# Order of weight rounding, layer norm steps, PSUM banks of the second sweep and SBUF alignment in a Mamba2 + MLP + FFN kernel

### What is the reference?

```python
h   = x + mamba2(rmsnorm(x, ln1_w), ...)             # 4 heads of 128, state 128, chunks of 128 tokens
mlp = silu(h2 @ gate_w.T) * (h2 @ up_w.T) @ down_w.T # h2 = rmsnorm(h, ln2_w), inner width 1792
x   = layernorm(x + h + mlp)
y   = (silu(x @ W_gate.T) * (x @ W_up.T)) @ W_down.T # inner width 1376
out = layernorm(x + y)
```

### Which lines change?

ScalarE's rounding of the weights two units ahead moves from between a unit's first copy and its silus to behind the silus; GpSimd's low half follows one unit later in its queue. The rounding for a next phase's first two units now always stands in the second sweep. The second sweep uses the set of banks in which the pairs were transposed, and waits for those pairs. The pairs and the loads and stores of the residual and result move to later steps. The layer norm's small operations are put singly between a unit's operations. The weight ring and the split activations start on multiples of 512 bytes, and `a_lo` moves beside `a_hi`.

```diff
-        first.append(last[-1])
+        first.append(1 - last[-1])
+def sweep_banks(ph, s):
+    return 1 - LAST_SET[ph] if s == 0 else LAST_SET[ph]
 def pair_steps(ph):
-    return (2, 5, 8, 11) if FS[ph] == F_MLP else (1, 3, 5, 7)
+    return (3, 6, 9, 12) if FS[ph] == F_MLP else (2, 4, 6, 8)
-    ring_at = place[0] = (place[0] + 63) // 64 * 64
+    ring_at = place[0] = (place[0] + 511) // 512 * 512
-    a_lo = [sb(f"a_lo{i}", [HALF], F32R) for i in range(STEP_BUFS)]
     prod = [sb(f"prod{i}", [2, HALF]) for i in range(2)]
+    place[0] = (place[0] + 511) // 512 * 512
     a_hi = [sb(f"a_hi{i}", [HALF], F32R) for i in range(STEP_BUFS)]
+    a_lo = [sb(f"a_lo{i}", [HALF], F32R) for i in range(STEP_BUFS)]
 # SyncE: stores of y and loads of the residual
-                    if ph and f == 4:
+                    store_act(g)
+                    if ph and f == F - 2:
                         for c in range(CPF):
                             store_y(ph - 1, 1, c)
-                    store_act(g)
-                    if f == 5:
-                        for c in range(CPF):
-                            load_res(ph, 0, c)
-                    if f == F - 4 and ph < NPH - 1:
+                    if f == F - 2 and ph < NPH - 1:
                         load_pair(ph + 1, 0)
...
+                        if s == 0 and f == 4:
+                            for c in range(CPF):
+                                load_res(ph, 0, c)
-                                if f == pair_steps(ph)[j]:
+                                if f == pair_steps(ph)[j] + 2:
-                        if s == 1 and f == 5:
+                        if s == 1 and f == 9:
                             for c in range(CPF):
                                 store_y(ph, 0, c)
 # TensorE: unit, down_step
+                if u == 0 and ph:
+                    pe.wait_ge(res_ready, CPF * (2 * ph - 1))
...
+                    elif f == 0 and ph < NPH - 1:
+                        pe.wait_ge(hf0_lo, PAIRS * (ph + 2))
+                        pe.wait_ge(hfx_lo, PAIRS * (ph + 2))
                     elif f == 0:
-                        pe.wait_ge(res_ready, CPF * 2 * ph + c + 1)
-                    psum = bank[UNIT_BANKS[1 - LAST_SET[ph]][c]]
+                        pe.wait_ge((silu0_done, u2_ready, prod0_ready, prod1_ready)[c], UNITS)
+                    psum = bank[UNIT_BANKS[sweep_banks(ph, s)][c]]
 # ScalarE: unit
                 nc.scalar.activation(u2[g % 2][:], b1[:], ACT.Copy).then_inc(p1_copied, 1)
-                if u and u + 2 < F:
-                    high_of_weights(g + 2)
-                if u == 0 and ph:
-                    for v in range(2):
-                        if last_down(ph - 1, v) + 5 >= FS[ph - 1]:
-                            high_of_weights(g + v)
...
                 nc.scalar.activation(b4[:], b4[:], ACT.Silu).then_inc(silu1_done, 1)
-                if u == 0 and ph:
+                if u + 2 < F and (u or ph):
                     high_of_weights(g + 2)
                 if u >= F - 3:
                     for f in range(F):
...
-                    if s == 1 and f == last_down(ph, v) + 5:
+                    if s == 1 and f == min(last_down(ph, v) + 5, F - 1):
                         high_of_weights(U0[ph] + F + v)
 # GpSimd: unit
-                if u + 2 < F:
-                    low_of_weights(g + 2)
+                if 0 < u < F - 1 and (u > 1 or ph):
+                    low_of_weights(g + 1)
+                if ph == 0 and u == 0:
+                    low_of_weights(2)
 # VectorE: layer norm, single steps
                 V.tensor_tensor(b4[:], b4[:], u2[i][:], ALU.add).then_inc(gate1_ready, 1)
+                meanwhile(1)
                 dve.wait_ge(silu1_done, g + 1)
...
-                meanwhile(1)
+                meanwhile(2)
...
-                            norm.part(2 * f + k)
+                            if k == 0 and f < 2:
+                                norm.stats(2 * f)
+                                norm.stats(2 * f + 1)
+                            elif k == 0 and f < F - 3:
+                                norm.small()
+                                norm.small()
+                            elif k == 0 and f < F - 1:
+                                norm.apply(2 * (f - F + 3))
+                                norm.apply(2 * (f - F + 3) + 1)
+                            elif k == 1 and f >= 2:
+                                norm.small()
...
-                        if s == 1:
-                            for k in (2 * f, 2 * f + 1):
-                                norm.part(k)
+                        if s == 1 and f < 2:
+                            norm.stats(2 * f)
+                            norm.stats(2 * f + 1)
+                        elif s == 1 and f < 7:
+                            for _ in range(4):
+                                norm.small()
+                        elif s == 1 and f < 9:
+                            norm.apply(2 * (f - 7))
+                            norm.apply(2 * (f - 7) + 1)
```

More of the change, by code:

```diff
@@ L75 @@
 LN_STEPS = CPF + 8 + 3 * NEWTON
+LN_SMALL = LN_STEPS - CPF
 PAR_CONVW = 0
@@ L1382, in add_results @@
                     dve.wait_ge(res_in[c], 16 * (n + 1))
-                    V.tensor_tensor(res[c][:], bank[UNIT_BANKS[1 - LAST_SET[ph]][c]][:], res[c][:],
+                    V.tensor_tensor(res[c][:], bank[UNIT_BANKS[sweep_banks(ph, s)][c]][:], res[c][:],
                                     ALU.add).then_inc(res_ready, 1)
@@ L1391, in __init__, with stats @@
                     self.root = None
+                    self.k = 0
                 def base(self, k):
                     return LN_STEPS * self.n + k
[L1396 to L1401, removed]
+                def stats(self, c):
+                    dve.wait_ge(res_ready, CPF * self.n + c + 1)
+                    V.bn_stats(f_stats[:, c, :], res[c][:]).then_inc(ln_step, 1)
@@ L1402, in moments, with small @@
+                def small(self):
+                    k = self.k
+                    if k >= LN_SMALL:
+                        return
+                    self.k += 1
                     n, base = CPF, self.base
                     even, odd = f_stats[:, :, 1], f_stats[:, :, 4]
-                    dve.wait_ge(ln_step, base(n))
-                    V.tensor_tensor(f_mean[:], even, odd, ALU.add).then_inc(ln_step, 1)
-                    V.tensor_tensor(f_dif[:], even, odd, ALU.subtract).then_inc(ln_step, 1)
@@ L1407, in moments @@
[L1407 to L1418, removed]
@@ L1420, in newton @@
-                def newton(self, steps):
-                    for _ in range(steps):
+                    if k == 0:
+                        dve.wait_ge(ln_step, base(n))
+                        V.tensor_tensor(f_mean[:], even, odd, ALU.add).then_inc(ln_step, 1)
+                    elif k == 1:
+                        V.tensor_tensor(f_dif[:], even, odd, ALU.subtract).then_inc(ln_step, 1)
+                    elif k == 2:
+                        V.tensor_tensor(f_m2[:], f_stats[:, :, 2], f_stats[:, :, 5], ALU.add).then_inc(ln_step, 1)
+                    elif k == 3:
+                        dve.wait_ge(ln_step, base(n + 2))
+                        V.scalar_tensor_tensor(out=f_tmp[:], in0=f_dif[:], scalar=0.25, in1=f_dif[:],
+                                               op0=ALU.mult, op1=ALU.mult).then_inc(ln_step, 1)
+                    elif k == 4:
+                        dve.wait_ge(ln_step, base(n + 1))
+                        V.tensor_scalar(f_mean[:], f_mean[:], 0.5, None, ALU.mult).then_inc(ln_step, 1)
+                    elif k == 5:
+                        dve.wait_ge(ln_step, base(n + 4))
+                        V.scalar_tensor_tensor(out=f_var[:], in0=f_m2[:], scalar=1.0 / DM, in1=f_tmp[:],
+                                               op0=ALU.mult, op1=ALU.add).then_inc(ln_step, 1)
+                    elif k == 6:
+                        dve.wait_ge(ln_step, base(n + 6))
+                        V.tensor_scalar(f_var[:], f_var[:], EPS, None, ALU.add).then_inc(ln_step, 1)
+                        self.root = InverseRoot(ln_step, base, f_var[:], f_rstd[:], f_tmp[:], n + 7)
+                    else:
@@ L1422, in newton, with apply @@
                         self.root.step()
-                def apply(self, chunks):
+                def apply(self, c):
                     assert self.root.rest() == LN_STEPS
[L1426 to L1438, removed]
+                    V.tensor_scalar(res[c][:], res[c][:], f_mean[:, c:c + 1], f_rstd[:, c:c + 1], ALU.subtract,
+                                    ALU.mult).then_inc(y_ready, 1)
@@ L1555, in meanwhile @@
                         if norm is not None:
-                            norm.part(2 * f + k)
-                        if ph == 0 and f == 0 and k == 1:
+                            if k == 0 and f < 2:
[9 more added lines that the diff above has]
+                                norm.small()
```

(19 more changed lines are left out.)

### What did one profiled run look like?

The page is one execution under the profiler, slowest core; times in us unless marked ns, Lnnn a source line. Parts: engine busy times, 40 slices in busy tenths (PEclk is TensorE's granted clock), DMA queues, the critical chain, the costliest instruction groups (busy, mean ns, idle before and its releaser), DMA issues.

```text
span 1179.4 us, 15422 instructions
## 1 busy us (share of the span) xinstructions
PE 1062.8 (90%) x5074; PEld 865.0 (73%) x5074; DVE 766.0 (65%) x1401; ACT 468.3 (40%) x785; POOL 669.7 (57%) x633
## 2 busy tenths in 40 slices
PE   5798988888747999989999999999999999999996
PEld 4676767676635778867887887778788778788784
DVE  6888878888864465478467555764754684764554
ACT  4555655555433233443233344422333432334320
POOL 6453546377743687653368875616777534887400
PEclk9898999999877999999999999999999999999998
DMA  4202021203020243642514436542345524244633
GB/s 180 90 28 72 28 71 44 71 27 108 27 89 36 104 161 115 219 160 81 188 54 143 152 117 212 180 152 98 106 151 187 200 89 170 72 145 164 200 103 111
DMA packets 68038, 138.83 MB, mean 118 GB/s; under 512 B 7680, under 2 KB 14080, under 8 KB 67840
## 3 DMA queue, kind: packets, MB, share of 16 engines
q1 hardware_dynamic: 67968, 137.95, 34.6%
HBM read 94.93 MB, written 42.99 MB: 117 GB/s over the span
## 4 chain that ended last, share of the span: by engine, by line
PE 61%; DVE 19%; issue 8%; POOL 6%; ACT 4%; DMA 1%; DVEq 0%; SPq 0%; ACTq 0%; POOLq 0%
PE bank L741 32%; PE bank L799 7%; PE bank L800 7%; PE bank L801 7%; DVE acc L1243 5%; POOL slot_lo L1607 3%; PE bank L599 1%; PE bank L601 1%; PE bank L600 1%; ACT slot_hi L966 1%; DVE y_lo_b L1280 1%; PE bank L610 1%; DVE a_lo L1374 1%; POOL hf_lo L1626 1%; PE bank L733 1%
## 5 line engine op out<-in xcount | busy, mean ns | idle before, releaser
L1607 POOL TENSOR_TENSOR slot_lo<-slot_raw,slot_hi 128x448 fp32r<-128x448 f32 x200 | 228.3, 1173 | 128.5 <-ACT slot_hi L966 128.5
L741 PE MATMUL bank<-hf_hi,slot_hi 128*128 128x512 f32 x700 | 276.6, 395 | 19.0 <-DVE hf_lo L1367 9.7
L741 PE MATMUL bank<-hf_hi,slot_lo 128*128 128x512 f32 x700 | 275.4, 393 | 0.0
L741 PE MATMUL bank<-hf_lo,slot_hi 128*128 128x512 f32 x700 | 275.2, 393 | 0.0
L741 PEld LDWEIGHTS bank<-hf_hi,slot_hi 128*128 128x128 f32 x700 | 133.3, 190 | 50.9 <-issue 10.1
L799 PE MATMUL bank<-dn_hi,a_hi 128*128 128x512 f32 x400 | 161.1, 403 | 7.7 <-DVE a_lo L1374 4.5
L1374 DVE TENSOR_TENSOR a_lo<-araw,a_hi 128x512 fp32r<-128x512 f32 x100 | 101.9, 1028 | 90.1 <-ACT a_hi L1018 89.8
L800 PE MATMUL bank<-dn_lo,a_hi 128*128 128x512 f32 x400 | 158.8, 397 | 0.0
L801 PE MATMUL bank<-dn_hi,a_lo 128*128 128x512 f32 x400 | 158.8, 397 | 0.0
L741 PEld LDWEIGHTS bank<-hf_hi,slot_lo 128*128 128x128 f32 x700 | 133.0, 190 | 28.2
L741 PEld LDWEIGHTS bank<-hf_lo,slot_hi 128*128 128x128 f32 x700 | 133.3, 190 | 27.6
(11 more groups left out here) (160 smaller groups left out, 1836.2 us busy)
## 6 DMA issues: line engine op xcount, KB each, us to landing
act_scratch<-prod SPq DMA_DIRECT2D x50, 512.0 KB, 2.9
araw<-act_scratch SPq DMA_DIRECT2D x100, 256.0 KB, 2.9
slot_raw<-in_w_gu SPq DMA_DIRECT2D x50, 384.0 KB, 4.1
dn_raw<-in_w_dn SPq DMA_DIRECT2D x50, 256.0 KB, 4.5
a<-in_w_gu SPq DMA_DIRECT2D x50, 128.0 KB, 3.5
xin<-in_x SPq DMA_DIRECT2D x16, 256.0 KB, 3.1
xres<-in_x SPq DMA_DIRECT2D x16, 256.0 KB, 2.6
h_scratch<-h1b SPq DMA_DIRECT2D x16, 256.0 KB, 2.8
```

The costliest lines, as they stand in the source:

```text
L741: mm = nc.tensor.matmul(psum[:], w[slot][:, wb, k, :], h[:, xb, k, :], start=start and k == 0 and i == 0, stop=k == 1 and i == 2, skip_gro ...
L1607: G.tensor_tensor(lo[:, part], w[:, part], hi[:, part].bitcast(F32), ALU.subtract).then_inc(wt_lo, 1)
```

### How long did it take before?

| what | value |
|---|---|
| time, median of 3 runs | 1177.64 us (1171.72 to 1178.81) |
| profiled execution: time, span | 1181.12 us, 1179.4 us |
| TensorE busy (matmul) | 1062.8 us, 90% |
| VectorE, ScalarE, GpSimd busy | 766.0, 468.3, 669.7 us |
| mean granted TensorE clock | 0.964 of full speed |
| one add on VectorE in a unit (L1465, 128x512) | 0.691 us |
| one silu on ScalarE (L1055, 128x512) | 0.582 us |
| one rounding of a down slice on ScalarE (L978, 128x512) | 0.622 us |

### Faster or slower?

The kernel needs nearly the same time, 0.37% less.

| | before | after |
|---|---|---|
| median | 1176.82 us (20 runs) | 1172.60 us (20 runs) |
| ratio | | 0.9963, 95% interval 0.9951 to 0.9976 |
| profiled execution: time, span | 1181.12, 1179.4 us | 1171.20, 1169.5 us |
| TensorE busy, mean granted clock | 1062.8 us, 0.964 | 1053.4 us, 0.966 |

The kernel is 0.37% faster, 4.2 us. The two profiled executions lie 10 us apart, more than the medians do, so the page alone does not give the sum; 2.5 us of the 10 lie ahead of the first unit, whose first matmul starts at 362.0 us before and at 359.4 us after.

A forecast was written before the change was run, and what follows sets the result against it. TensorE was taken to bound the units and the sweeps. Removed waits of about -14 us and added waits of +13 and +4.6 us summed to +3 us, no change at the 1% level: 1180 us, range 1166 to 1194.

The forecast's parts named there:

- slow case: Whole kernel: the added costs of 18 us come and the gaps only move to other waits, 1195 us; chance of slower 0.25.
- The aligned addresses I give nothing: Weight ring and split activations started on multiples of 512 bytes: no effect on the time.
- the pace of the units for the sweeps too: Down sweeps: matmuls take 0.2275 us each, as in the units, so a down step of 12 takes 2.73 us.
- Waits removed: TensorE's waits for adds behind unit matmuls (7.2 us), result adds (3.2), most of transposes' 4.0 for the norm: about -14 us.
- The last unit behind three down subtractions: Each phase's last unit: low half ready near 12.8 us, wanted at 9.6; 3.2 us stall in four phases, +13 us.
- Second sweep behind the last pair: Sweep 1 in phases 0 and 1 waits for the last pair's low half, about 2.3 us late each, +4.6 us.

### Why the prediction missed the gain

Forecast was no change, 1180 us, with 14 us of waits removed and 18 us added. Measured was 1172.6 us against 1176.8, ratio 0.9963 (0.9951 to 0.9976): within 1% and within the range of 1166 to 1194, but a gain clear of the noise where +3 us were forecast. (That range did not reach the 1195 us of its own slow case.)

The main cause of the gain is the address of the split activations. They are the stationary operand of the down sweeps and by the allocation began 384 bytes past a multiple of 512; on a multiple of 512 a sweep matmul starts every 227.1 ns instead of every 232.5, 6.5 us over 1200 of them. With the addresses alone changed, the old kernel took 1171.25 us against 1176.72 (ratio 0.9959, 0.9943 to 0.9976). With all of the change but the activations put back at 384, the changed kernel took 1178.67 us (ratio to the old kernel 1.0016, 0.9998 to 1.0033).

- **"The aligned addresses I give nothing": this is the step that failed.** A term was put at nothing, with no reason given, that is worth 6.5 us by the pace and 5.5 us by the time of the old kernel with the addresses alone. The page before held the hint: a sweep's matmuls have means of 403, 397 and 397 ns, a unit's 395, 393 and 393, at the same shape. Means mix in starts at the lower clock; the medians (393 against 389) do not. The prediction took the pace of the units for the sweeps too, 2.73 us for a step of 12; at 232.5 ns it was 2.79.
- **Waits removed, forecast 14 us.** From 420 us on, units no longer wait for the adds and copies (7.2 us to none) nor sweeps for the result adds (3.2 us to none); transposes still wait 2.2 us of 4.0 for the norm. 12.2 us of idle time went there, and another 2.1 us in units ahead of 420 us, which the forecast did not count.
- **The last unit behind three down subtractions, forecast 3.2 us in each phase, 13 us.** In each phase GpSimd makes the low half of the last unit's weights behind three subtractions for the down weights, and TensorE waits for it. The mechanism was there in all four phases: 9.6 us of idle time, up to 2.5 us each. In phase 1 the low half ended 12 us after the add that closes the third unit from the end began, where 12.8 was forecast from that unit's end. With that low half put ahead of the subtractions the kernel took 1160.77 us, so the stall was worth 11.8 us, part of it through the clock.
- **Second sweep behind the last pair, forecast 4.6 us in two phases.** The second sweep now waits for the low half of the last transposed pair. It was 7.0 us, in three phases: the pair of the third phase, for which the forecast had no wait, is late too.
- **The sum of these.** Without the addresses the change is worth +1.9 us (none to +3.9), where +3 was forecast. That this comes so near is in part luck: of the two added waits one was put 3.4 us too high and the other 2.4 us too low. Added and removed waits nearly cancel, and what remains of the measured outcome is the addresses.

The forecast priced waits by their idle time alone; a lower clock behind them has a price too. From 420 us to the end of the last sweep either trace has five stretches at a granted clock of 0.5. In the kernel before, three of them follow waits that the change removed (at 624, 845 and 1026 us); in the changed kernel, four follow waits that it added (550, 717, 956 and 1086 us). Over the runs, the mean granted clock has a median of 0.966 for the kernel before and 0.962 for the changed one, and 0.966 with the last unit's low half put first.

One such stretch: in the changed kernel, after the 2.3 us wait for the last pair in phase 0, the chain shows sweep matmuls 0.43 us apart, at a granted clock of 0.5, the lower of the two levels (1.2 GHz), before they come back to 0.23.

```profile
546.34 2.91 POOL hf_lo L1649
...
550.46 0.43 PE bank L810
550.89 0.43 PE bank L811
551.31 0.43 PE bank L812
...
554.65 0.23 PE bank L810
```

The Trainium skill, "TensorE: Matmul & The Clock Gate", section "Wait — 56ns, not 53.3ns?", gives 426.7 ns from start to start for 512 columns at the lower clock, and the trace agrees (0.43 us).

### What carries over to other kernels?

Compare the medians, or the distances of the starts, of matmuls of one shape between the stages of a kernel: here the sweeps were 2.5% slower than the units at the full clock without any wait, and moving their stationary operand in memory was enough to end that. When work is delayed in an in-order queue, look at the ends of the loop, where other work joins the queue: here three subtractions put ahead of the last unit's cost 11.8 us, nearly three times what the whole change gained. A change of several parts that exchanges waits is best run in its parts; its net time says nothing of any one of them.

### What did the runs show of the hardware?

- The pace of fp32r matmuls (128x128 on 128x512) depends on where the stationary operand begins: from start to start 232.8 ns with it put at 384 bytes past a multiple of 512 (232.5 in the kernel before) and 227.1 to 227.3 at 0. Units, whose stationary weights lay at 256 before and at 0 after, took 226.8 and 226.9. Where the moving operand begins (0 or 256) made no difference to the sweeps, in one run. Other offsets were not tried, nor was it shown what in the chip makes the difference, or whether it is TensorE's reading of these tiles or the other engines' writing of them; the weight loads themselves have the same median, 188 ns, in both cases.
- The best pace here is 226.8 ns. The Trainium skill, "TensorE: Matmul & The Clock Gate", section "Back-to-back issue gap", has 518 cycles for 512 columns in its table of the gap of isolated matmuls, an estimate of 215.8 ns at 2.4 GHz. These matmuls, each with a weight load of its own, are slower than that, and for them the measurement decides.
